# Making u = dt * x on GpSimd instead of VectorE in a selective-scan block

## The edit

GpSimd makes u of groups 1 to 3, at its step 13 of the group before (steps 13, 29 and 45), ahead of that step's v; it waits for the group's softplus. VectorE makes u for group 0 alone, and adds the reset column after its scans of steps 13, 29 and 45, where it did so after those of steps 11, 19 and 34. ScalarE's program is as it was.

```diff
+U_STEP = N - 3
...
             for step in range(STEPS):
                 g, n = divmod(step, N)
+                if n == U_STEP and g + 1 < NG:
+                    pool.wait_ge(s["dt_done"], g + 1)
+                    for kt in range(GK * (g + 1), GK * (g + 2), 2):
+                        pool.tensor_tensor(u_sb[:, kt % UR:kt % UR + 2], dt_sb[:, kt:kt + 2], xc_sb[:, kt:kt + 2], ALU.mult).then_inc(s["u_done"], 1)
                 pool.wait_ge(*slot_in("b_in", BR, step))
...
             def make_u(kt):
 
-                if kt < GK:
-                    dve.wait_ge(s["dt_read"], kt + 2)
-                else:
-                    dve.wait_ge(s["dt_done"], kt // GK)
-                if kt >= UR:
-                    dve.wait_ge(s["v_ready"], GK // 2 * N * (kt // GK - 1))
+                dve.wait_ge(s["dt_read"], kt + 2)
                 dve.tensor_tensor(u_sb[:, kt % UR:kt % UR + 2], dt_sb[:, kt:kt + 2], xc_sb[:, kt:kt + 2], ALU.mult).then_inc(s["u_done"], 1)
...
             def time_steps(g):
                 kt = GK * g
-                make_u(kt)
-                make_u(kt + 2)
                 dve.wait_ge(s["u_done"], kt // 2 + 2)
...
-                for group in softplus_units(step):
-                    time_steps(group)
+                if n == U_STEP and g + 1 < NG:
+                    time_steps(g + 1)
```

## What the kernel has to compute

```python
def step(h, inp):
    x_t, dt_t, B_t, C_t = inp
    dA = jnp.exp(dt_t[..., None] * A)
    dBx = dt_t[..., None] * B_t[:, None, :] * x_t[..., None]
    h = dA * h + dBx
    y = jnp.einsum('bdn,bn->bd', h, C_t)
    return (h, y)
...
dt = jax.nn.softplus(dt + dt_bias[None, :, None])
```

## Baseline

| what | value |
|---|---|
| median of 3 runs (lowest to highest) | 653.82 us (652.9 to 669.3) |
| profiled execution, its own time | 654.23 us |
| span of its slowest core (all cores) | 652.4 us (644.0 to 652.4) |
| VectorE busy | 542.8 us (83%) |
| TensorE matmuls busy | 468.8 us (72%) |
| GpSimd busy | 380.2 us (58%) |
| ScalarE busy | 331.8 us (51%) |
| GpSimd's v, 128 multiplies | 303.5 us, from 162.3 us into the span |
| VectorE's scans, 256 | 293.0 us |
| ScalarE's exponentials, 256 | 176.0 us |

### Profiler output for the unedited kernel

How to read it: one execution, slowest core, us unless ns; L and a number is a source line. 1 busy time by engine, 2 the same in 40 slices (tenths; PEclk the granted TensorE clock), 3 DMA queues, 4 the chain that set the end, 5 groups by cost and what they waited for, 6 DMA issues and landing times. The chain is left out here.

```text
span 652.4 us, 6453 instructions; the slowest of 8 cores (644.0 to 652.4 us)
## 1 busy us (share of the span) xinstructions
PE 468.8 (72%) x1860; PEld 293.1 (45%) x1860; DVE 542.8 (83%) x1178; ACT 331.8 (51%) x539; POOL 380.2 (58%) x169
## 2 busy tenths in 40 slices
PE   0495799999699969879976667884689989440004
PEld 0273577775566646545533333443444444440003
DVE  5794866543979699689997799999999977799997
ACT  2411232225668968968888679894444521240002
POOL 0544514300989869749999399998777800088000
PEclk9999799999799989889999699997698888565557
DMA  8996411301523322123266144565044310000001
GB/s 238 329 341 191 150 65 65 98 0 56 173 65 129 105 76 80 64 69 125 76 231 251 39 177 178 190 212 227 22 141 145 113 65 0 1 2 1 1 1 65
DMA packets 25397, 74.26 MB, mean 114 GB/s; under 512 B 4034, under 2 KB 4418, under 8 KB 24274
## 3 DMA queue, kind: packets, MB, share of 16 engines
q1 hardware_dynamic: 25362, 73.85, 33.4%
HBM read 72.76 MB, written 1.08 MB: 113 GB/s over the span
## 5 line engine op out<-in xcount | busy, mean ns | idle before, releaser
L833 POOL TENSOR_TENSOR vy<-u_sb,bbc 128x1024 f32<-128x1024 f32 x128 | 303.5, 2400 | 92.1 <-DVE hring L984 51.9
L984 DVE TENSOR_TENSOR_SCAN hring<-bank_pair,vy 128x512 f32<-128x512 f32 x256 | 293.0, 1202 | 27.5 <-issue 19.2
L713 ACT ACTIVATE bank_pair<-dt_sb,alog 128x512 f32<-128x512 f32 x256 | 176.0, 690 | 85.8 <-DVE hring L984 84.7
L451 PE MATMUL bank<-idn,hring 128*128 128x128 f32 x512 | 76.4, 297 | 58.4 <-DVE hring L984 58.4
L364 PE MATMUL bank<-hT_part,w_parts 128*128 128x512 f32 x384 | 100.0, 415 | 13.2 <-DVE tmp L949 9.8
L451 PEld LDWEIGHTS bank<-idn,hring 128*128 128x128 f32 x512 | 61.3, 150 | 103.1 <-DVE hring L984 97.8
L465 PE MATMUL bank<-tmp,idn 128*128 128x512 f32 x192 | 97.9, 636 | 3.4 <-DVE zth L1003 3.4
L364 PEld LDWEIGHTS bank<-hT_part,w_parts 128*128 128x128 f32 x384 | 73.8, 194 | 36.2 <-issue 15.8
L806 POOL TENSOR_TENSOR w_parts<-wring,w_parts 128x1024 fp32r<-128x1024 f32 x16 | 38.2, 2392 | 63.3 <-DVE w_parts L908 43.7
L529 PE MATMUL bank<-wring,z_sb 128*128 128x512 f32 x128 | 68.9, 694 | 1.6 <-DVE z_sb L1023 1.6
L694 ACT ACTIVATE tmp<-bank,ccm 128x512 f32<-128x512 f32 x96 | 64.9, 676 | 0.0
(11 more groups left out here) (153 smaller groups left out, 518.9 us busy)
## 6 DMA issues: line engine op xcount, KB each, us to landing
wring<-in_w_in SPq DMA_DIRECT2D x32, 512.0 KB, 3.5
bbc<-b_rows SPq DMA_DIRECT2D x64, 256.0 KB, 4.3
wring<-in_w_mod SPq DMA_DIRECT2D x32, 512.0 KB, 5.2
dt_sb<-in_w_mod_cols SPq DMA_DIRECT2D x8, 1024.0 KB, 13.7
wring<-in_w_out SPq DMA_DIRECT2D x16, 512.0 KB, 4.2
vy<-in_x SPq DMA_DIRECT2D x4, 512.0 KB, 8.9
u_sb<-in_x SPq DMA_DIRECT2D x1, 1024.0 KB, 11.7
out_y<-dt_sb SPq DMA_DIRECT2D x2, 512.0 KB, 3.0
```

Source lines behind the costliest of these rows:

```text
L451: mm = pe.transpose(ps[4 + tt][:, j * P:(j + 1) * P], hring[:, (GK * step + j) % HR, M0 + tt * P:M0 + (tt + 1) * P], idn[:])
L713: act.activation(ps[6 + i % 2][:], dt_sb[:, kt, :], ACT.Exp, scale=alog[:, kt, n:n + 1]).then_inc(s["da_ready"], 1)
L833: pool.tensor_tensor(vy[:, i % VR:i % VR + 2], u_sb[:, kt % UR:kt % UR + 2], b, ALU.mult).then_inc(s["v_ready"], 1)
L984: dve.tensor_tensor_scan(hring[:, i % HR], ps[6 + i % 2][:], vslot(i), 0.0, ALU.mult, ALU.add).then_inc(s["scan_done"], 1)
```

## Timing with the edit

Change in run time: +0.98%.

The changed kernel takes 660.89 us (median of 6 runs, 658.69 to 690.79) against 654.02 us (median of 6) for the kernel before, in the same runs. The ratio is 1.0098 with a 95% interval of 1.0073 to 1.0123: about 1% slower. The longest runs of both kernels are disturbed ones, and the ratio leaves them out.

What follows compares the result with a forecast made beforehand. VectorE's scans, fed by GpSimd's v and ScalarE's exponentials, were taken as the chain while groups 0 to 2 are scanned. Sum: 653.8 - 13.9 (u) + 1 (late v) + 1.5 (TensorE) = 642.4 us; predicted 642.5, range 639 to 650.

Steps and rivals of the forecast that it cites:

- the u multiplies lay on VectorE's chain and were worth 13.9 us: VectorE between back-to-back scans: three pairs of u multiplies, 4.64 us each, hidden by nothing, leave its chain, 13.9 us.
- GpSimd has six v tiles in hand, about 6.9 us: GpSimd's lead over the scans: six v tiles ahead, about 6.9 us, of which u at step 13 eats 4.7.
- 1 us for late v: VectorE's scans: 1 us allowed as lost to v arriving late; GpSimd's lead returns during VectorE's softplus stalls.
- strongest opposite way: Lead already small at step 13, or GpSimd slower beside scans: three insertions each stall VectorE 4.7 us or more, giving 655.
- the reset column stays at 0.23 us: VectorE after the u multiplies leave: the 0.23 us reset stays on its chain.
- 1.5 us go to TensorE: TensorE, busy 26.00 of 28 us, loses pauses in which it catches up with its transposes; 1.5 us allowed.

## Afterwards

### Why the prediction was wrong

A gain of 11 us was forecast (642.4 us by the sum), and the kernel became 1% slower, 660.89 against 654.02 us.

- **That the u multiplies lay on VectorE's chain and were worth 13.9 us: right about the path.** They are gone, 13.8 us on core 3. With both new costs removed, GpSimd still making u, the kernel took 644.99 us against 654.64 us for the kernel before in the same runs, so moving u can pay.
- **That GpSimd has six v tiles in hand, about 6.9 us, and that 4.7 us of u fit into them, with 1 us for late v: this step failed.** GpSimd makes two tiles at a time, and while it makes them VectorE uses up two others. When u begins, four finished tiles are left at most, 4.57 us of scans, while GpSimd needs 4.67 us for u and then 2.33 us for the next pair of v: 4.67 + 2.33 - 4.57 = 2.4 us short. Measured were 2.70, 2.91 and, at step 45, 4.60 us; there a wait of 2.70 us for a late load of B had taken GpSimd's lead from 3.3 to 0.4 us six steps earlier. On core 3 VectorE waited 10.2 us for v, where 1 us was allowed and the kernel before had none. The prediction's strongest opposite way had named this stall, 655 us, but the range of 639 to 650 left it out.
- **That the reset column stays at 0.23 us: this step failed too.** The additions took 2.36, 2.36 and 4.65 us on core 3, and the same within 0.11 us on all eight cores, because VectorE's addition has to wait until GpSimd's running multiply ends. Before, it came while GpSimd was idle with a full ring; a busier GpSimd no longer is. With the addition on ScalarE (0.29 us each) and all else as in the changed kernel, the time was 651.88 us, 0.3% faster than the kernel before in the same runs (654.64 us), where the changed kernel is 1% slower. The Trainium skill, page "SBUF — State Buffer", section "Who interferes with whom", states this: a VectorE tensor_scalar can enter a two-port mode, shares a pair of SBUF ports with GpSimd, and whichever comes second waits for the whole instruction of the other; ScalarE waits for nobody. The trace agrees: the addition of 128x4 lasted 0.21 us beside an idle GpSimd and 2.36 us behind one multiply. The 4.65 us of step 45 are more than the page states: the addition waited for two multiplies, though by the recorded starts it came before the second. The kernel before had the sign of the wait as well: of the two reset columns of the first group, ahead of the scans, the first lasted 0.23 us and the second, beside a GpSimd multiply, 2.35 us. It was not among the rows that the sum rested on.
- **That 1.5 us go to TensorE, which loses its time to catch up: right in kind, too small.** The scans' waits that do not end with v grew from 27.3 to 31.1 us (medians of the eight cores), 3.8 us, and by 5.0 us in the kernel with both costs removed. The new ones over 1 us all follow a wait of ScalarE for TensorE: in the changed kernel 2.4 to 3.2 us at step 21 on seven cores, and 1.3 to 2.5 us at step 48 on all eight.

The main cause: GpSimd's u costs VectorE 10.2 us of waits for v, and a GpSimd that right after u is catching up and never idle holds up three tiny additions by 8.7 us; together 18.9 us against 13.8 us gained, and waits behind TensorE add the rest (1.9 us on core 3, 3.8 us in the median). With the addition moved to ScalarE alone the kernel took 651.88 us, 9.0 less than the changed one; with u made by GpSimd in the stall as well, while the scans wait for ScalarE's table loads and softplus, 644.99 us, 6.9 less again. Moving u into the stall alone gave 649.57 us, 11.3 less, but that shortened the additions too, from 9.4 to 3.3 us (median), since they now often met an idle GpSimd; so 11.3 and 9.0 us overlap and do not add up to the 15.9 us of both.

What stays open: why the addition waits for one multiply at steps 13 and 29 and for two at step 45, and why the load of B came late. That this load made the wait of step 45 longer is read from the traces; no kernel with earlier loads of B was run, and none with a deeper ring of v.

### What to carry to other kernels

When work is moved to the engine that feeds a ring, count only the finished entries as its lead, and add the time to make the next one to what is inserted: here 4.67 + 2.33 us against four scans. Put the insertion where the consumer stands still anyway; with the addition on ScalarE, the same multiplies made during the softplus stall gave 644.99 us; at steps 13, 29 and 45 they gave 651.88 us. Where a wait is put down to one of two things that an instruction needs, look up when each was done: here waits of 3.4 us named for GpSimd were ScalarE's. And before GpSimd is made busier, look for small VectorE instructions from SBUF to SBUF that so far fell into its idle time: each may then last as long as a whole GpSimd multiply or two, and ScalarE is a place for them.

### What the runs showed of the hardware

A VectorE addition of 128x4 elements, 0.21 to 0.23 us alone, was held for as long as a GpSimd multiply had to run when it came. With u made in the softplus stall it took 0.39, 0.70, 0.86, 0.91, 1.41 and 1.69 us at step 29 on six cores, each time ending 0.03 to 0.04 us after the multiply. The longest took 4.65 us: it missed the end of one multiply and waited for two back-to-back ones. That happened at step 45 on every core of the changed kernel. All of it counts as busy time of VectorE in the profile. The u multiplies of the kernel before, taken as one block of 4.64 us in the prediction, had the same wait in them. The timeline of VectorE in the kernel before, cut at the second multiply:

```profile
234.16 3.36 DVE L969 TENSOR_TENSOR u_sb<-dt_sb,xc_sb 128x1024 f32<-128x1024 f32 x1
```

The first of the two began at 232.88 us and was done about 1.3 us later, and the second took 3.36 us, while GpSimd was inside its run of 230.81 to 236.44 us. GpSimd was held as well: its two v multiplies of that run took 5.63 us, where two take 4.67 us when VectorE only scans. The multiply alone takes 1.2 us on VectorE (the shortest was 1199 ns) and 2.35 us on GpSimd. So of each pair's 4.64 us on VectorE some 2.2 us (an estimate: 4.64 - 2 x 1.2) was this wait. The scans, one operand in PSUM and one in SBUF, kept 1.2 us each beside a GpSimd that never paused.
